# A two-layer image kernel: v made in stage 2 and kept in DRAM, six pairs convolved in stage 3, gated branches added to x1 in the output by transfers

**Profiler page.** One profiled execution on the slowest core, in us unless ns is written; L12 is line 12 of the kernel. 1 busy time (PEld: TensorE's weight loads), 2 busy tenths in 40 slices (PEclk: granted clock), 3 DMA queues, 4 the chain that ended last, 5 costly groups with the idle time before them and its releaser, 6 DMA issues.

```text
span 803.4 us, 15328 instructions; the slowest of 8 cores (799.2 to 803.4 us)
## 1 busy us (share of the span) xinstructions
PE 713.9 (89%) x4191; PEld 571.5 (71%) x4191; DVE 606.2 (75%) x831; ACT 481.4 (60%) x1064; POOL 333.6 (42%) x352
## 2 busy tenths in 40 slices
PE   2688999999789999997799999995999998998775
PEld 2678889888679999996689888883555555554443
DVE  5867999996167778785254554556999999999995
ACT  2445666776346666665477877775555555555443
POOL 1000011010015555554144333331377887878786
PEclk9897999999879999999999999999787888889998
DMA  7982333332535455541100000003032333232213
GB/s 195 232 235 67 93 106 97 103 94 67 157 105 172 158 174 179 175 159 40 53 1 1 2 1 1 2 1 118 27 105 87 110 120 117 80 118 92 73 59 106
DMA packets 57010, 77.96 MB, mean 97 GB/s; under 512 B 5848, under 2 KB 24032, under 8 KB 56928
## 3 DMA queue, kind: packets, MB, share of 16 engines
q1 hardware_dynamic: 52256, 68.59, 27.3%
q0 software_dynamic: 4672, 8.39, 4.3%
HBM read 51.79 MB, written 25.17 MB: 96 GB/s over the span
## 4 chain that ended last, share of the span: by engine, by line
PE 61%; DVE 19%; issue 10%; ACT 7%; DMA 2%; DVEq 0%; ACTq 0%; SPq 0%; POOL 0%; POOLq 0%
DVE ring L1127 12%; PE bank L643 5%; PE bank L701 4%; PE bank L785 4%; PE bank L645 4%; PE bank L678 4%; PE bank L665 4%; PE bank L672 3%; PE bank L754 3%; PE bank L601 3%; DVE ring L1332 3%; PE bank L603 2%; PE bank L602 2%; PE bank L775 2%; PE bank L855 2%
## 5 line engine op out<-in xcount | busy, mean ns | idle before, releaser
L1127 DVE SCALAR_TENSOR_TENSOR ring<-plane_a,taps,ring 128x1024 f32<-128x1024 f32 x112 | 198.0, 1778 | 4.0
L1140 DVE SCALAR_TENSOR_TENSOR ring<-plane_a,taps,ring 128x1024 f32<-128x1024 f32 x105 | 132.8, 1277 | 6.9 <-PE bank L645 4.7
L1332 DVE TENSOR_TENSOR ring<-ring,bank 128x260 f32<-128x260 f32 x128 | 45.8, 420 | 83.0 <-ACT ring L998 83.0
L1424 POOL TENSOR_TENSOR ring_r<-ring,ring_r 128x512 fp32r<-128x512 f32 x31 | 40.0, 1289 | 114.9 <-ACT ring_r L947 114.9
L1416 POOL DMA_DIRECT2D ring_r<-in_patches x32 | 16.9, 534 | 163.1 <-PE bank L645 163.1
L601 PE MATMUL bank<-ring_r,weights_high 128*128 128x512 f32 x128 | 69.2, 541 | 7.5 <-DVE ring L1379 6.2
L1468 POOL TENSOR_TENSOR ring<-ring 128x512 f32<-128x512 f32 x31 | 50.5, 1629 | 55.0 <-ACT ring L1050 53.7
L1477 POOL TENSOR_TENSOR ring<-ring 128x512 f32<-128x512 f32 x31 | 66.6, 2150 | 11.0 <-DVE ring L1379 11.0
L785 PE MATMUL bank<-ring,squares 128*128 128x260 f32 x256 | 64.6, 396 | 5.0 <-DVE ring L1332 4.3
L1471 POOL TENSOR_TENSOR ring<-ring 128x512 f32<-128x512 f32 x31 | 60.8, 1961 | 6.3 <-POOL ring L1468 6.3
L643 PE MATMUL bank<-ring,plane_a 128*128 128x128 f32 x256 | 60.3, 320 | 0.0
(11 more groups left out here) (171 smaller groups left out, 1894.8 us busy)
## 6 DMA issues: line engine op xcount, KB each, us to landing
ring<-x_scratch SPq DMA_DIRECT2D x64, 256.0 KB, 3.0
ring_r<-in_patches POOLq DMA_DIRECT2D x32, 256.0 KB, 3.1
q_scratch<-ring SPq DMA_DIRECT2D x32, 256.0 KB, 2.0
ring<-q_scratch SPq DMA_DIRECT2D x32, 256.0 KB, 3.4
ring<-in_x SPq DMA_DIRECT2D x32, 256.0 KB, 3.8
x_scratch<-ring SPq DMA_DIRECT2D x32, 256.0 KB, 2.2
out<-ring SPq DMA_DIRECT2D x32, 256.0 KB, 3.1
plane_a<-in_x SPq DMA_DIRECT2D x14, 512.0 KB, 8.5
```

What stands on the lines that cost most here:

```text
L1127: ins = v.scalar_tensor_tensor(out=eight(slots), in0=tap_rows(t // 2, own[m]), scalar=taps[:, own[m]:own[m] + 1], in1=eight(slots if m els ...
L1140: v.scalar_tensor_tensor(out=eight(parts(n)), in0=tap_rows(n, own[m]), scalar=taps0[:, own[m]:own[m] + 1], in1=eight(parts(n) if m else se ...
L1332: last = v.tensor_tensor(ring[:, prod(t, i), 0:4 * KW], ring[:, spec_x(xs), 0:4 * KW], bank[:, ss, 0:4 * KW], ALU.mult)
```

**Starting point.**

| | before |
| --- | --- |
| time, median of 3 runs | 810.35 us (809.31 to 871.27) |
| the profiled execution's time | 804.98 us |
| its span on the slowest core (all cores) | 803.4 us (799.2 to 803.4) |
| busy: PE, DVE, ACT, POOL | 713.9, 606.2, 481.4, 333.6 us |
| moved by DMA | 77.96 MB |
| chain that ended last | PE 61%, DVE 19%, issue 10%, ACT 7% |

**Computes.**

```python
q_s, k_s, v_s = split(conv1x1(W_qkv, x1))
v_s_conv = depthwise_conv3x3(v_s, W_dw)
attn  = softmax(einsum('bhcn,bhdn->bhcd', q, k) * scale_s)
out_s = conv1x1(W_proj_s, einsum(attn, v) + v_s_conv)
xf    = rfft2(x1)
out_f = irfft2(xf * rfft2(conv1x1(W_ff2, gelu(conv1x1(W_ff1, x1)))))
out_f = conv1x1(W_proj_f, out_f)
gate_f = sigmoid(conv1x1(W_gsf, out_s) + b_gsf)
gate_s = sigmoid(conv1x1(W_gfs, out_f) + b_gfs)
return x1 + out_s * gate_s + out_f * gate_f
```

**Patch.** v is made in stage 2, by three passes over the two rounded parts of x1 that ff1 also reads, and stored in DRAM; x1 itself is stored straight into out. In stage 3 v is loaded into the frame as soon as the rows of plane_a under it have been read, and six of the sixteen pairs of chunks are convolved there. In the out stage both gated products are made by VectorE, and GpSimd issues transfers that add them to out. The matmuls with proj_f and gate_fs take the unsplit operand (fp32) in place of two rounded parts (fp32r), so that cut_outf goes. GpSimd clears the frame's edges.

```diff
-WHOLE = ["q0", "k0", "v0", "q1", "k1", "proj_s", "ff2", "gate_sf", "v1"]
-SPLIT = ["gate_fs", "proj0", "ff1", "proj_f"]
+WHOLE = ["q0", "k0", "v0", "q1", "k1", "proj_s", "ff2", "gate_sf", "proj_f", "gate_fs"]
+SPLIT = ["proj0", "ff1", "v1"]
...
 # SyncE
-                sp.dma_start(x1_d[chunk_of(t)], flat(x1_out(t))).then_inc(x1_stored[t % 2], 16)
+                sp.dma_start(image_rows(out, chunk_of(t)), flat(x1_out(t))).then_inc(x1_stored[t % 2], 16)
+
+            def store_v(t):
+                done(sp, v_copied, t)
+                sp.dma_start(v_d[chunk_of(t)], flat(v_out(t))).then_inc(v_stored[t % 4], 16)
...
-            skewed([(0, load_x1), (8, reload_x1), (12, store_y)])
+            def load_v(t):
+                done(sp, cols_made, last_over(t))
+                moved(sp, v_loaded, t, 4)
+                sp.dma_start(rows_of(inner_a, t), four(v_d[t])).then_inc(v_loaded[t % 4], 16)
+
+            skewed([(0, load_v)])
...
 # TensorE, stage 2
+            def make_v(t):
+                x1_low_made(pe, t)
+                done(pe, x1_done, min(t + 2, STEPS - 1))
+                done(pe, v_copied, t, 1)
+                mm_split(bank[:, 3, :], (high("v1"), low("v1")), (rounded(x1_high(t)), rounded(x1_low(t)))
+                         ).then_inc(v_made, 1)
...
 # TensorE, out
-            def make_v(t):
-                moved(pe, x1_loaded, t)
-                done(pe, v_saved, t, 2)
-                mm(bank[:, v_bank(t), :], weight("v1"), flat(x1_in(t)), start=True, stop=True).then_inc(v_made, 1)
...
             def project_f(t):
-                parts = rounded(outf_high(t)), rounded(outf_low(t))
-                mm_split(bank[:, 2 + t % 2, :], (high("proj_f"), low("proj_f")), parts)
-                mm_split(bank[:, 4, :], (high("gate_fs"), low("gate_fs")), parts).then_inc(outf_made, 1)
+                done(pe, outf_copied, t)
+                done(pe, f_gated, t, 2)
+                mm(bank[:, 2 + t % 2, :], weight("proj_f"), flat(outf(t)), start=True, stop=True).then_inc(outf_made, 1)
+
+            def make_gate_s(t):
+                done(pe, gate_s_done, t, 1)
+                mm(bank[:, 4, :], weight("gate_fs"), flat(outf(t)), start=True, stop=True).then_inc(gate_s_made, 1)
+
+            skewed([(0, columns_back), (0, lead(2, project_s)), (0, lead(1, make_gate_f)), (1, project_f), (1, make_gate_s)])
...
 # ScalarE, stage 2
+            def copy_v(t):
+                done(act, v_made, t)
+                moved(act, v_stored, t, 3)
+                op(flat(v_out(t)), bank[:, 3, :], ACT.Copy).then_inc(v_copied, 1)
...
 # VectorE
+            def early_tap_count(t):
+                return min(max(3 * (t - 7) // 2, 0), early_taps)
+
+            def tap_count(t):
+                return min(early_taps + 5 * (t + 1) // 2, all_taps)
+
+            def taps_beside_spectra(t):
+                taps_of_v(early_tap_count(t - 1), early_tap_count(t))
+
+            def taps_beside_gates(t):
+                taps_of_v(tap_count(t - 1), tap_count(t))
+
+            skewed([(5, join_halves), (2, multiply), (0, softmax), (0, taps_beside_spectra)])
+            taps_of_v(early_tap_count(STEPS - 1), early_taps)
...
+                v.tensor_tensor(flat(gated_f(t)), bank[:, 2 + t % 2, :], flat(gate_f(t)), ALU.mult).then_inc(f_gated, 1)
...
+                v.tensor_tensor(flat(gated_s(t)), flat(out_s(t)), flat(gate_s(t)), ALU.mult).then_inc(s_gated, 1)
+
+            skewed([(2, gate_out_f), (2, gate_out_s), (0, taps_beside_gates)])
...
 # GpSimd
-            skewed([(7, before_last(gate_out_s)), (8, before_last(finish))])
+            def add_f(t):
+                done(pool, f_gated, t)
+                g.dma_start(image_rows(out, t), flat(gated_f(t)), accum_op=ALU.add).then_inc(f_added[t % 4], 16)
+
+            def add_s(t):
+                if t < STEPS - 1:
+                    done(pool, s_gated, t)
+                    moved(pool, f_added, t)
+                else:
+                    pool.wait_ge(last_gated, 1)
+                g.dma_start(image_rows(out, t), flat(gated_s(t)), accum_op=ALU.add).then_inc(s_added[t % 4], 16)
+
+            skewed([(0, before_last(add_f)), (1, add_s)])
```

More of the change, by code:

```diff
@@ L152, in before, with lead, rest @@
     return rest
+def lead(ahead, stage):
+    def rest(t):
+        if t + ahead < STEPS:
+            stage(t + ahead)
+    return rest
 def after(first, stage):
@@ L174, in conv_seq_kernel @@
         squares = sb("squares", [128, len(SQUARES), 128])
-        weights = sb("weights", [128, len(WHOLE) + 1, 128])
+        weights = sb("weights", [128, len(WHOLE), 128])
         weights_high = sb("weights_high", [128, len(SPLIT), 128], F32R)
@@ L209, in conv_seq_kernel @@
         bank = ctx.enter_context(nc.psum_tensor("bank", [128, 8, 512], F32))
-        x1_d = nc.dram_tensor("x1_scratch", (STEPS, 128, CHUNK), F32, kind="Internal").ap()
+        v_d = nc.dram_tensor("v_scratch", (STEPS, 128, CHUNK), F32, kind="Internal").ap()
         q_d = nc.dram_tensor("q_scratch", (STEPS, 128, CHUNK), F32, kind="Internal").ap()
@@ L257, in q_out, with q_in, x_in_b @@
         def q_out(t): return (16, 17, 30)[t % 3]
-        def q_in(t): return 26 + t % 4
-        def x_in_b(t): return (4, 8, 9, 15)[t % 4]
+        def q_in(t): return 26 + t % 3
+        def x_in_b(t): return (4, 8, 9)[t % 3]
         def gram_parts(t): return 0 + 2 * (t % 2)
@@ L264, in x1_out, with x1_low, v_out @@
         def x1_out(t): return 20 + t % 2
-        def x1_low(t): return 32 + t % 4
+        def x1_low(t): return (15, 32, 33)[t % 3]
+        def v_out(t): return (29, 34, 35)[t % 3]
         def out_t(t): return 24 + t % 2
@@ L280, in corner, with convs_v, conv_v, out_s @@
         def corner(t): return 30 + t % 2
[L283 to L294, removed]
+        def convs_v(n): return (26, 28, 32, 34, 0, 2)[n % 6]
+        def conv_v(t): return convs_v(t // 2) + t % 2
+        def out_s(t): return 4 + t % 5
+        def gate_f(t): return (9, 10, 11, 30)[t % 4]
+        def gated_s(t): return 12 + t % 4
+        def gated_f(t): return 16 + t % 4
+        def y_in(t): return 20 + t % 2
+        def outf(t): return 22 + t % 2
+        def gate_s(t): return 24 + t % 2
+        early_pairs = 6
         def rows_of(image, t):
@@ L317, in turned_bank, with outf_bank, out_s_bank, last_over @@
         def turned_bank(t): return 2 if t < STEPS - 1 else 7
-        no_v = STEPS - 7
-        def v_bank(t): return (0, 7)[t % 2]
+        def outf_bank(t): return (1, 6)[t % 2]
+        def out_s_bank(t): return (0, 7)[t % 2]
+        def last_over(t):
+            return min(STEPS, -(-((t + 1) * ROWS + 1) * PAD // (GROUP * H))) - 1
         def in_place(t, k):
@@ L392, in conv_seq_kernel @@
         gram_high_done, gram_low_done = stage("gram_high_done"), stage("gram_low_done")
-        outf_low_done = stage("outf_low_done")
         projected = stage("projected")
@@ L416, in conv_seq_kernel @@
         v_made = stage("v_made")
-        v_saved = stage("v_saved")
+        v_copied = stage("v_copied")
         seeded_v = stage("seeded_v")
@@ L423, in conv_seq_kernel @@
         outf_made = stage("outf_made")
+        gate_s_made = stage("gate_s_made")
         gate_s_done = stage("gate_s_done")
@@ L428, in conv_seq_kernel @@
         gate_f_done = stage("gate_f_done")
[L429 to L433, removed]
+        f_gated = stage("f_gated")
+        s_gated = stage("s_gated")
+        last_gated = sem("last_gated")
         dve_chain = sem("dve_chain")
@@ L463, in conv_seq_kernel @@
         x_reloaded = [sem(f"x_reloaded{i}") for i in range(4)]
-        x1_loaded = [sem(f"x1_loaded{i}") for i in range(4)]
-        x1_reloaded = [sem(f"x1_reloaded{i}") for i in range(2)]
-        y_stored = [sem(f"y_stored{i}") for i in range(4)]
+        v_stored = [sem(f"v_stored{i}") for i in range(4)]
+        v_loaded = [sem(f"v_loaded{i}") for i in range(4)]
+        f_added = [sem(f"f_added{i}") for i in range(4)]
+        s_added = [sem(f"s_added{i}") for i in range(4)]
         def at_least(eng, s, count):
@@ L503, in moved, with adds @@
             at_least(eng, sems[(t - ago) % len(sems)], ((t - ago) // len(sems) + 1) * 16)
+        def adds(sems, i):
+            return len(range(i, STEPS - int(sems is f_added), len(sems)))
         def all_moved(eng, sems):
@@ L547, in load_chunk @@
             def load_chunk(t):
-                done(sp, read_made, t, 4)
+                done(sp, read_made, t, 3)
                 moved(sp, q_stored, chunk_of(t))
                 sp.dma_start(flat(q_in(t)), q_d[chunk_of(t)]).then_inc(q_loaded[t % 4], 16)
-                done(sp, x1_done, t, 4)
+                done(sp, x1_done, t, 3)
                 sp.dma_start(flat(x_in_b(t)), image_rows(x, chunk_of(t))).then_inc(x_reloaded[t % 4], 16)
@@ L559, in store_q @@
                 if t == STEPS - 4:
-                    for n in range(4):
+                    for n in range(3):
                         load_chunk(n)
@@ L565, in store_x1 @@
```

(182 more changed lines are left out.)

54 lines of the change are left out of this document (8 added, 46 removed).

**Estimate beforehand.** TensorE was to bind stage 2 and, with VectorE freed, the out stage. From 810 us, plus 23 (stage 2), plus 8 (stage 3), minus 44 (out) made 797, stated as 799; range 768 to 824.

**Outcome.** New time over old: 1.086, so slower.

The change made the kernel slower: 882.11 us (median of 4 runs, 874.71 to 887.07), a ratio to the kernel before of 1.086, 95% interval 1.068 to 1.105. The ratio is taken between executions in which no die of the chip ran slow (809.31 and 810.35 us before; 877.47, 886.74 and 874.71 us after), and the raw median of before in this comparison, 840.81 us, has two slow ones among its four. The profiled execution took 877.47 us, its span 875.6 us.

A forecast was written before the change was run, and what follows sets the result against it.

The forecast's parts named there:

- Stage 2 grows by 23 us, three passes of TensorE a step.: Stage 2: v's three passes of about 0.42 less 0.17 us on TensorE, the bound, add 0.75 us a step, plus 23.
- In stage 3, 1.5 taps a step just fill VectorE's idle half: plus 8 us.: Stage 3: 1.5 taps a step of about 1.5 us fill VectorE's idle half; 8 us for friction and last six taps.
- The out stage gets 44 us shorter.: Out stage: VectorE is freed, TensorE binds at about 6.3 us a step; 214 us where it took 258, minus 44.
- That case: Out stage: with the same TensorE work at full clock, the stage would be some 35 us shorter, the kernel about 765.
- The accumulating transfers take over 4 us each and set the step at 8 us or more: Out stage: 63 ordered transfers, two a step, make out 268 us or more, kernel about 850; strongest way to slower side.
- the transfers and the clock: Out stage: ordered transfers bring the kernel to about 850; a clock falling further as TensorE fills gives back most gain.

**Why the prediction was wrong.**

The kernel was forecast at 799 us, with a range of 768 to 824, and took 882.11 us (877.5 in the profiled execution). What decided it is the order in which two engines issue their work. In stage 2 the load of the next q stood in SyncE's queue behind a store that waits for x1 made just before; moving it ahead (and the x load a step later) brought the kernel to 822.4 us. In stage 3 VectorE ran its early taps between the products and the join that TensorE was waiting for; putting them ahead of the products brought it to 842.4 us. Both together gave 789.4 us, 2.2% faster than before (95% interval 2.0 to 2.4%), so the rest of the change, taken together, is a gain.

Point by point:

- "Stage 2 grows by 23 us, three passes of TensorE a step." This step failed, and it is most of the miss: the stage grew by 101.5 us. Only the added matmuls were priced. The diff also took the slots of q and x from four to three and the lead of x1's store from four steps to three, so that each q load was issued after x1 of three chunks back and most of its 2.9 us (median; 2.6 to 4.8) lay open in every step: TensorE waited 51.5 us for it between 230 and 440 us, where it had waited 2.8 between 230 and 350. Of the 101.5 us the order of issue accounts for 57. Whether a fourth slot would have done as much with the old order was not tried. The rest, some 43 us, is a step of 5.89 us against 4.62, with both orders mended. Some 0.6 of these 1.27 us is TensorE's own work (before it was busy for the whole step, now for 89% of it), where 0.75 had been counted, and about as much is a wait for add_x, which was put at nothing.
- "In stage 3, 1.5 taps a step just fill VectorE's idle half: plus 8 us." This step failed too. The amount of work was about right (a tap there took 1.42 us, where 1.5 was counted; the step before was 4.94 us from start to start and not 4.4) and its place was not looked at: the stage grew by 41.5 us. VectorE was half idle, but it was idle while it waited for ScalarE, and the taps were issued behind the products, where they held up the join, then rows_back, columns, the split, and the next products. With the taps ahead of the products the stage grew by 10 us only, near the 8 that were forecast. A part of the 41.5 us is the clock: after a wait of TensorE the granted clock fell to 0.50 in windows of 2 us, and eight matmuls took 1.91 us in place of 1.13.
- "The out stage gets 44 us shorter." The direction and the reason were right, the size too small: 69.4 us. TensorE became the bound, as said, but at a granted clock of 1.00 and 5.16 us a step, where 6.3 us at 0.81 had been counted. With the records as they lasted at full clock (275 and about 596 ns) the same sum, eight short and ten long less 18 times 0.17 us, gives 5.1 us: the term that was mis-sized is the clock. That case had been named and priced, at some 35 us less, which makes 179 us of the 214 for the stage; it took 177.5. Why the clock was at 1.00 stays open. VectorE's taps fell from 1778 to 1282 ns once GpSimd added nothing beside them, as forecast (1277). The Trainium skill (GPSIMD Engine Reference, section 1, Specifications) says that GpSimd shares its SBUF interfaces with VectorE and that instructions with two SBUF inputs contend for them; a tap is one, and the trace agrees.
- "The accumulating transfers take over 4 us each and set the step at 8 us or more", the way to the slower side. The price was right and the way was not: such a transfer landed after 5.3 us (median of 63), two of them a step, but only the second of a chunk waits for the first, and the chunks overlapped. The DMA share was 0.80, and TensorE was busy 60.00 of 60 us.
- The other ways that were named, the transfers and the clock, all lay in the out stage, where the change looked largest. The loss came from the two stages ahead of it, which were priced as sums of busy time.

**What to carry to other kernels.**

A stage whose engines hand chunks round to one another is not priced by adding busy times: write down the round (which instruction waits for which, in each queue's order) and see whether the new work stands on it. Two things in a diff give it away: a ring of buffers that loses a slot, or a store or load that moves nearer to its producer, and new work issued between two instructions of an in-order queue of which another engine awaits the second. Idle time can be filled for nothing only where the engine waits, so the work has to be issued ahead of that wait.

**What the runs showed of the hardware.**

TensorE's clock didn't follow how busy the engine was. In the profiled execution of the kernel before, the out stage ran at 0.81 for windows on end (575 to 700 us: 0.80 or 0.81 on all eight cores), between the levels of 1.2 and 2.4 GHz, with TensorE busy 56.95 of 60 us. In the changed kernel it was busy all of the time, on fp32 matmuls alone, and the clock was at 1.00, the level of 2.4 GHz: on the slowest core in every window from 705 to 860 us, and over 700 to 860 us at 0.98 to 1.00 on all eight. With either or both of the two orders of issue mended it was at 1.00 on all eight cores, too, over 140 to 150 us of the out stage. The Trainium skill (TensorE: Matmul & The Clock Gate, Part 1) describes a peak-current limiter that holds a whole die at 13/16 of the clock, 0.812, once three of its cores run dense matmuls, and advises to budget for it. The 0.81 of the kernel before agrees with that number. The changed kernel, dense on all eight cores at 1.00, doesn't follow the advice, and with fp32 in place of the fp32r passes in the kernel before two cores of a die were at 0.81 and the other two at 1.00, which doesn't agree with a whole die. Here the measurements decide. In seven executions of the unchanged kernel before, too, the mean clock over the span went by pairs of cores (0 and 1, 2 and 3, 4 and 5, 6 and 7): the two of a pair were within 0.007 of each other, and some pairs stood at 0.931 to 0.941, the others at 0.957 to 0.967, with times of 806.78 to 808.65 us. That the changed kernel's fp32 matmuls are what kept its clock at 1.00 is not shown: the unchanged kernel differs from one execution to the next, and with fp32 in it one pair still stood low.

In stage 3 of the changed kernel the slowest core fell to 0.50, the level of 1.2 GHz, in some windows of 2 us (600 to 602, 614 to 616), after TensorE had waited for the join: a round that leaves TensorE waiting also slows the matmuls that follow (the eight of rows_back took 1.91 us at 599 us, and 1.13 us at 587 us at a clock of 1.00).

GpSimd's own instructions got slower with VectorE's taps in the stage: its small edge operation of 128x8 took 207 ns on average before and 631 ns with the taps behind the products. With the taps ahead of the products it took 207 ns again, and another of its operations, of 128x252, went to 1216 ns from 723 before. The profile's spans of GpSimd are rough, but the one that is slow moved with the taps.
